# VectorE takes its share of the second half from SBUF instead of from a PSUM copy, beside GpSimd, in a three-layer factorization kernel

### What is the reference?

```python
def _L0_rec_ref(embeddings, W0, W1, W2):      # (2048, 32, 16), W: (32, 32 or 64, 64)
    x0 = embeddings
    xk = x0
    outs = []
    for W in (W0, W1, W2):
        xk = jax.nn.relu(jnp.einsum('bmd,bhd,mhk->bkd', x0, xk, W))
        outs.append(jnp.sum(xk, axis=2))
    return jnp.concatenate(outs, axis=1)
```

### What does the change do?

VectorE's one chunk of half 1 in each stage of layers 1 and 2 reads its second operand from `half1` in SBUF, and waits for `half1_ready` in place of `xk1_ready`. ScalarE's copy into `xk1` (`fill_xk1`) is gone; the refill of a `half1` buffer now waits for VectorE's chunk of two stages earlier in place of the copy. `xk1` remains as a turning buffer of the first period.

```diff
                     if s == 1:
-                        dve.wait_ge(xk1_ready, w.n(4, big_ord(k) + 1))
-                        if w.tc == 0 and k == 3:
-                            dve.wait_ge(half1_ready, 1)
+                        dve.wait_ge(half1_ready, w.n(4, big_ord(k) + 1))
...
-                    xk = xk1 if s else xk0[half_of(w, k)]
+                    xk = half1[:, big_ord(k) % 2, :] if s else xk0[half_of(w, k)][:, :]
                     i = nc.vector.tensor_tensor(
                         zv[:, z % NZV, 0:na], x0rot[:, slot, a:a + na, :],
-                        xk[:, :].unsqueeze(1).to_broadcast([128, na, PAIRW]), ALU.mult)
+                        xk.unsqueeze(1).to_broadcast([128, na, PAIRW]), ALU.mult)
...
                     act.wait_ge(zp_ready, pool_made(w.back(back), kb))
-                    act.wait_ge(xk1_ready, w.n(4, o - 1))
+                    act.wait_ge(zv_ready, vec_made(w.back(back), kb, half1_chunks(kb)))
                 fill(half1[:, o % 2, :], parity, 1).then_inc(half1_ready, 1)
...
-            def fill_xk1(w, k):
-                o = big_ord(k)
-                act.wait_ge(half1_ready, w.n(4, o + 1))
-                if w.u is not None or 4 * w.tc + o > 0:
-                    kb, back = {1: (5, 1), 3: (1, 0), 4: (3, 0), 5: (4, 0)}[k]
-                    act.wait_ge(zv_ready, vec_made(w.back(back), kb, half1_chunks(kb)))
-                for blk in range(2):
-                    last = nc.scalar.copy(xk1[:, BLK * blk:BLK * blk + BLK],
-                                          half1[:, o % 2, BLK * blk:BLK * blk + BLK])
-                last.then_inc(xk1_ready, 1)
```

More of the change, by code:

```diff
@@ L553, in period @@
                 relu(before, 5)
-                fill_xk1(w, 1)
                 relu(w, 0)
@@ L558, in period @@
                 fill_xk0(w, 3)
-                fill_xk1(w, 3)
                 relu(w, 1)
@@ L579, in rest @@
                 fill_xk0(w, 4)
-                fill_xk1(w, 4)
                 relu(w, 3)
@@ L583, in rest @@
                 fill_xk0(w, 5)
-                fill_xk1(w, 5)
                 relu(w, 4)
@@ L603, in _ @@
             relu(When(NPERIOD - 1), 5)
-            fill_xk1(end, 1)
             relu(end, 1)
```

### What does the profiler show before the change?

How to read it: one execution, slowest core, us unless ns; L and a number is a source line. 1 busy time by engine, 2 the same in 40 slices (tenths; PEclk the granted TensorE clock), 3 DMA queues, 4 the chain that set the end, 5 groups by cost and what they waited for, 6 DMA issues and landing times.

```text
span 1042.0 us, 16507 instructions
## 1 busy us (share of the span) xinstructions
PE 1034.3 (99%) x4804; PEld 346.2 (33%) x4804; DVE 949.2 (91%) x536; ACT 764.4 (73%) x1293; POOL 877.5 (84%) x211
## 2 busy tenths in 40 slices
PE   8999999999999999999999999999999999999998
PEld 3333333333333333333333333333333333333332
DVE  5899998999989989899898989999899998998986
ACT  1777768778687877878777787776877878787782
POOL 3997978789787896978969788797878979789695
PEclk9999999999999999999999999999999999999999
DMA  9999096591967839478385974928869196792500
GB/s 239 250 256 268 22 236 148 134 237 38 229 141 160 193 94 233 97 180 209 86 185 119 217 171 106 225 70 195 183 142 234 37 230 135 165 212 67 119 1 8
DMA packets 67440, 163.36 MB, mean 157 GB/s; under 512 B 27936, under 2 KB 28192, under 8 KB 67360
## 3 DMA queue, kind: packets, MB, share of 16 engines
q1 hardware_dynamic: 66304, 160.49, 66.2%
q10 hardware_dynamic: 1056, 1.84, 0.7%
HBM read 160.69 MB, written 9.96 MB: 164 GB/s over the span
## 4 chain that ended last, share of the span: by engine, by line
PE 98%; DVE 1%; DMA 1%; ACTq 0%; issue 0%; ACT 0%; DVEq 0%
PE acc L634 97%; PE acc L658 1%; DMA w0t_sb<-w0t 1%; PE xk L650 0%; DVE zv L431 0%; DVE zv L410 0%; PE xk L667 0%; ACTq L211 0%; DVE sums L374 0%; ACTq L591 0%; ACT act_sb L488 0%; ACTq L590 0%; ACTq L589 0%; DVE rows L380 0%; DVEq L424 0%
## 5 line engine op out<-in xcount | busy, mean ns | idle before, releaser
L345 POOL TENSOR_TENSOR zp<-x0rot,half 128x2048 f32<-128x2048 f32 x192 | 871.8, 4571 | 150.4 <-ACT half L503 134.4
L410 DVE TENSOR_TENSOR zv<-x0rot,xk 128x2048 f32<-128x2048 f32 (+1 forms) x410 | 883.0, 2202 | 73.9 <-ACT xk L503 56.3
L634 PE MATMUL acc<-zv,w_sb 128*64 128x512 f32 x3160 | 712.1, 593 | 0.6 <-DVE zv L410 0.6
L634 PEld LDWEIGHTS acc<-zv,w_sb 128*64 128x64 f32 x3160 | 226.0, 137 | 454.1 <-issue 397.7
L634 PE MATMUL acc<-zp,w_sb 128*64 128x512 f32 x1536 | 362.4, 592 | 0.0
L503 ACT COPY xk<-act_sb 32x512 f32<-32x512 f32 x504 | 292.7, 581 | 67.3 <-DVE zv L410 61.3
L503 ACT COPY half<-act_sb 32x512 f32<-32x512 f32 x504 | 310.6, 616 | 7.8 <-ACT act_sb L488 0.9
L488 ACT ACTIVATE act_sb<-acc 128x512 f32<-128x512 f32 x96 | 57.3, 597 | 179.2 <-PE acc L634 171.5
L634 PEld LDWEIGHTS acc<-zp,w_sb 128*64 128x64 f32 x1536 | 111.4, 137 | 218.2 <-issue 216.5
L532 ACT COPY xk<-half 128x512 f32<-128x512 f32 x126 | 69.8, 587 | 1.5
L374 DVE TENSOR_REDUCE sums<-act_sb 128x32 f32<-128x512 f32 x96 | 65.0, 678 | 5.5 <-ACT act_sb L488 5.5
(11 more groups left out here) (15 smaller groups left out, 11.4 us busy)
## 6 DMA issues: line engine op xcount, KB each, us to landing
x0rot<-x_twice SPq DMA_DIRECT2D x380, 256.0 KB, 7.9
x0rot<-x_twice SPq DMA_DIRECT2D x254, 128.0 KB, 8.4
x0rep<-xt SPq DMA_DIRECT2D x126, 128.0 KB, 2.8
x_twice<-xt SPq DMA_DIRECT2D x64, 128.0 KB, 10.2
out<-rows SPq DMA_DIRECT2D x124, 12.0 KB, 6.5
x0rot<-x_twice ACTq DMA_DIRECT2D x4, 256.0 KB, 9.4
w_sb<-w SPq DMA_DIRECT2D x2, 512.0 KB, 15.9
x0rep<-xt ACTq DMA_DIRECT2D x2, 128.0 KB, 2.7
```

The costliest lines, as they stand in the source:

```text
L345: i = nc.gpsimd.tensor_tensor(zp[:, zi], x0rot[:, slot, CH * c:CH * c + CH, :], half1[:, o % 2, :].unsqueeze(1).to_broadcast([128, CH, PAI ...
L410: i = nc.vector.tensor_tensor(zv[:, z % NZV, 0:na], x0rot[:, slot, a:a + na, :], xk[:, :].unsqueeze(1).to_broadcast([128, na, PAIRW]), ALU ...
L634: last = nc.tensor.matmul(acc[half_of(w, k)][K * blk:K * blk + K, :], lhsT, z[:, i, BLK * blk:BLK * blk + BLK], start=first, stop=end)
```

### How long did it take before?

| | before |
|---|---|
| median of 3 runs | 1043.97 us (1043.03 to 1044.12) |
| the profiled execution | 1043.84 us, span 1042.0 us |
| TensorE (PE) busy | 1034.3 us, 99% |
| VectorE (DVE) busy | 949.2 us, 91% |
| GpSimd (POOL) busy | 877.5 us, 84% |
| ScalarE (ACT) busy | 764.4 us, 73% |
| granted TensorE clock | 0.999 |
| the chain that ended last | PE 98%, DVE 1%, DMA 1% |

### What was expected?

TensorE was taken to bound the kernel; 94 us of VectorE waits in 900 us against 63 us of slack left 31, 36 over the whole kernel, so 1080 us. Predicted 1078 us, range 1043 to 1125.

### Did it help?

The kernel now needs 5.8% more time.

The kernel after took 1104.51 us in the median (1104.14 to 1105.59, four runs), against 1043.76 us for the kernel before on the same chip: a ratio of 1.0585, 95% interval 1.0566 to 1.0603. It is 60.7 us slower.

The account below looks back on a forecast made before the run.

Parts of the forecast that it names:

- TensorE bounds the kernel before, and ScalarE's copies are worth nothing: TensorE busy all 900 us from 100 to 1000; removing 69.8 us of ScalarE copies off the path buys nothing.
- The clue: GpSimd's 4571 ns for elements costing VectorE about 2280, as if its two SBUF operands came through one read path.
- A wait of 1.7 us in each of the 64 stages: VectorE's half-1 chunk would start at 505.7, GpSimd's products end at 507.43; some 55 stages in 900 us make 94 us.
- The 2 us by which VectorE's chunk puts off GpSimd's next product are taken by GpSimd's slack: GpSimd's next product, ready at 507.62, is put off some 2 us, which its slack of 127 us per 900 takes.
- VectorE's idle time as slack: VectorE's 63 us of slack in 900 set against 94 us of waits: 31 us too much, 36 over the whole kernel.
- That the two reads pass side by side at full speed: Rival: VectorE's and GpSimd's SBUF reads don't block each other, time stays at 1044 us; within 0.2% had 0.28.
- That the waits stay within the slack: Rival: waits fit VectorE's slack and three buffers, TensorE never starves, time stays at 1044 us; within 0.2% had 0.28.

### Why was the prediction right on the cause and too low on the size?

The kernel was predicted to go from 1044 to 1078 us and took 1104.51 us: slower as forecast, but by 60.7 us in place of 34.

**The main cause.** VectorE's chunk with two SBUF operands and GpSimd's products, which also read SBUF, exclude each other for a whole instruction. The 64 chunks took 3928 ns in the mean where they had taken 2280, 105.5 us in all. With that operand back in PSUM, and the copies left out all the same, the kernel took 1043.59 us; with the SBUF operand and the copies kept it took 1108.24 us. In the run with the operand back in PSUM the chunk reads the tile of the other half, so its products are wrong, and so they are in the runs told of below that have the SBUF operand in some of the stages only; the amount and order of the work are the same. The Trainium skill states this rule ("SBUF — State Buffer", Who interferes with whom; Summary: rules for kernel authors): a VectorE instruction with two SBUF inputs contends with a GpSimd instruction that reads SBUF, and the one that comes second blocks fully until the first is done. The trace agrees: each of the chunks that met a running product, 33 of 64, ended 2.15 us after it, and a product that began just ahead of the chunk's turn took up to 6672 ns in place of 4571. That only GpSimd's reads matter, and not its writes, no run here shows.

**TensorE bounds the kernel before, and ScalarE's copies are worth nothing: right.** TensorE was busy in all of 900 us (in 867.5 after the change). Without the 69.8 us of copies, and with the operand in PSUM, the ratio was 0.9991 (0.9972 to 1.0011).

**The clue led to the right rule.** The prediction read GpSimd's 4571 ns for a chunk that costs VectorE 2280 as two SBUF operands through one path, and made VectorE's second SBUF operand wait for that path. The runs show the exclusion. Why a product takes GpSimd twice as long they don't show.

**A wait of 1.7 us in each of the 64 stages: right in the mean (1.65 us) by luck, as two errors cancel.** The figure was read at one place of the timeline, in a stage 5. In the kernel before, GpSimd has 1.7 us left when the chunk of stages 4 and 5 starts, but in stages 1 and 3 it isn't running, save for one chunk at either end of the kernel. With the SBUF operand in stages 1 and 3 alone the chunks took 2393 ns and the kernel 1046.02 us; with it in stages 4 and 5 alone the kernel took 1090.06 us. So half of the stages have nearly no wait, and the other half has nearly twice what was read (3.2 us in the mean).

**The 2 us by which VectorE's chunk puts off GpSimd's next product are taken by GpSimd's slack: wrong.** The chunk of stage 4 holds that product for 2.1 us, and GpSimd goes into stage 5 with a gap of at most 0.2 us. So the chunk of stage 5 finds it 2.1 us further back: with stage 5 alone in SBUF its chunk took 3880 ns, a wait of 1.6 us; with stage 4 in SBUF as well it took 5.89 us, a wait of 3.6 us, and in the full change 6.3 us, a wait of 4.0 us. Each chunk of stage 4 waits 2.3 us there and not 1.7, as the chunk of stage 3 puts GpSimd off too: with stages 1 and 3 alone in SBUF it had 2.5 us left at that point. GpSimd's idle time as a share of a stretch said nothing of this; nearly none of it lies between stages 4 and 5.

**VectorE's idle time as slack: wrong, and this is the term that the sum lost most by.** The prediction set 63 us of idle in 900, 73 us over the kernel, against some 109 us of waits, and got 36 us. It said that the time would be longer if the idle time couldn't all be used, but gave that no size. The waits were 105.5 us, but VectorE's idle time fell by only 41 us (92.8 to 51.8), and the span grew by 61.8. What counts is the idle time between a wait and the point at which TensorE runs out of products. In the kernel before, a period of 63.6 us has 2.1 us of it before stage 5, which takes up most of stage 4's 2.3 us. Behind stage 5's wait of 4.0 us come only 0.6 us, before stage 1; the rest reaches TensorE, and in the full change a period takes 67.3 us. The 1.4 us of idle time before stage 4 are never used (1.6 us in the full change): there VectorE waits for ScalarE's fill, the fill follows a ReLU that waits for TensorE, and so it comes later by as much as TensorE does. With stage 5 alone in SBUF, 25.6 us of waits used up 9.7 us of VectorE's waits for TensorE (13.8 to 4.1) and none of its waits for ScalarE (56.3 to 56.1), and the kernel took 1058.09 us, 13.4 more than the kernel before; with stage 4 alone, 26.9 us of waits brought the waits for ScalarE down to 32.6 us, and the kernel took 1049.18 us, 4.5 more. That the idle time before stage 4 moves along is read from the timelines; no run changed that wait alone.

**The rivals.** That the two reads pass side by side at full speed is excluded by the chunks that waited. That the waits stay within the slack holds for one pair of stages only (1 and 3, ratio 1.0015, 0.9999 to 1.0031).

### What carries over to other kernels?

Before VectorE gets a second SBUF operand beside a busy GpSimd, look up in the timeline, for each stage of the period and not for one, what GpSimd is doing when that instruction starts. A copy into PSUM that looks wasteful can be what keeps the two apart, and can be free: here 69.8 us of copies cost nothing measurable. Count an engine's idle time as slack only where it comes after the delay and before the bounding engine runs out of work; idle time that ends on the bounding engine's own results, by way of a third engine, moves along with it. Where an instruction turns longer while its form stays the same, suspect a wait: the page of this kernel counted the wait as busy time, with no idle time ahead of it.

### What did the runs show of the hardware beyond what was expected?

GpSimd doesn't keep the path across back-to-back products: in each of the 33 cases VectorE's chunk got in right behind the product that was running. In the 32 with a product to follow, that one was held (by about 2.1 us, 6607 to 6672 ns in all), though in the record it starts 0.03 to 0.09 us before the one ahead ends. So the longest wait of VectorE was 4.05 us, one product less 0.5, and not the rest of GpSimd's nine products in a row. VectorE's chunk with two SBUF operands, when nothing meets it, takes 2276 to 2289 ns, the same as with one in PSUM. The profile shows the wait inside the duration of the blocked instruction, on both engines.
